# The matmuls of a folded convolution stream their moving operand column by column, and the SiLU behind them writes contiguously

### What does this kernel compute?

```python
xi, z = jnp.split(x @ in_w.T, 2, axis=-1)
xc = _silu(_dwconv2d(jnp.transpose(xi, (0, 3, 1, 2)), conv_w, conv_b))
x_hw = xc.reshape(Bn, C, L)                                # rows of the image, one after the other
x_wh = jnp.transpose(xc, (0, 1, 3, 2)).reshape(Bn, C, L)   # columns of the image
xs = jnp.stack([x_hw, x_wh, x_hw[..., ::-1], x_wh[..., ::-1]], axis=1)
proj = jnp.einsum('bgcl,gdc->bgdl', xs, xproj_w)
...
dts = jax.nn.softplus(jnp.einsum('bgrl,gcr->bgcl', dtr, dt_w) + dt_b[None, :, :, None])
ys = _selective_scan(xs, dts, -jnp.exp(Alog), Bs, Cs, Dp)
```

### What was edited?

All five matmuls of the convolution get their moving operand through a rearranged view, width outside and height inside, so that neighbouring columns of the stream lie 18 elements apart in `X1P` and 16 apart in `X1Q`. The result stands in PSUM in column order, and the SiLU reads and writes contiguously. The zero matmul ahead of the convolution is gone; the others of its kind stay.

```diff
+        def by_columns(t):
+            return t.rearrange("p h w -> p w h")
...
             step_weights()
-            keep_warm(1)
             pe.wait_ge(cw_ready, 2)
             pe.wait_ge(ld_small, 16)
             pe.wait_ge(rows_zero, 5)
             pe.wait_ge(x1_ready, 1)
             conv = bank(B_CONV)[:, 0:L]
-            pe.matmul(conv, CW[0:HALF, 5, :], step_window(5)[0:HALF], start=True, stop=False)
+            pe.matmul(conv, CW[0:HALF, 5, :], by_columns(step_window(5)[0:HALF]), start=True, stop=False)
             pe.wait_ge(x1_ready, SH)
             for s in range(3):
-                pe.matmul(conv, CW[:, s, :], step_window(s), start=False, stop=False)
+                pe.matmul(conv, CW[:, s, :], by_columns(step_window(s)), start=False, stop=False)
             pe.wait_ge(x1q_ready, 2)
-            pe.matmul(conv, CW[:, 3, :], X1Q[:, :, :], start=False, stop=True).then_inc(conv_done, 1)
+            pe.matmul(conv, CW[:, 3, :], by_columns(X1Q[:, :, :]), start=False, stop=True).then_inc(conv_done, 1)
...
             act.wait_ge(conv_done, 1)
-            act.activation(XK[:, :].rearrange("p (w h) -> p h w", h=HH), bank(B_CONV)[:, 0:L].rearrange("p (h w) -> p h w", h=HH), ACT.Silu,
+            act.activation(XK[:, :], bank(B_CONV)[:, 0:L], ACT.Silu,
                            bias=col(CONVB)).then_inc(xk_ready, 1)
```

### What does the profiler show before the change?

How to read it: one execution, slowest core, us unless ns; L and a number is a source line. 1 busy time by engine, 2 the same in 40 slices (tenths; PEclk the granted TensorE clock), 3 DMA queues, 4 the chain that set the end, 5 groups by cost and what they waited for, 6 DMA issues and landing times.

```text
span 75.6 us, 1329 instructions; the slowest of 8 cores (74.5 to 75.6 us)
## 1 busy us (share of the span) xinstructions
PE 66.0 (87%) x444; PEld 43.3 (57%) x444; DVE 56.8 (75%) x107; ACT 49.0 (65%) x102; POOL 24.9 (33%) x49
## 2 busy tenths in 40 slices
PE   5997496779999999996999979979999998997940
PEld 2344473544464577773885747848885774755510
DVE  4437856998699096889999999999997288269720
ACT  1565399899632627999899995969941468229500
POOL 7930035864998423080000013234312005003200
PEclk9999999999999999999999999999999999999999
DMA  0879999910000000034441000000000000000001
GB/s 3 230 92 282 275 328 206 258 27 9 0 0 0 4 9 0 0 74 104 104 104 35 0 0 0 0 4 9 0 0 0 0 0 0 0 0 0 0 0 35
DMA packets 2902, 4.14 MB, mean 55 GB/s; under 512 B 880, under 2 KB 2448, under 8 KB 2768
## 3 DMA queue, kind: packets, MB, share of 16 engines
q1 hardware_dynamic: 2704, 4.00, 21.4%
q10 hardware_dynamic: 192, 0.06, 0.4%
HBM read 3.21 MB, written 0.07 MB: 43 GB/s over the span
## 4 chain that ended last, share of the span: by engine, by line
PE 49%; issue 12%; DVE 11%; ACT 10%; DMA 7%; POOL 3%; SPq 3%; POOLq 1%; DVEq 0%
DMA SELPH<-in_selph 7%; PE PSUM L637 7%; PE PSUM L516 5%; DVE HST L1150 4%; PE PSUM L485 4%; PE PSUM L839 3%; PE PSUM L793 3%; PE PSUM L615 3%; PE PSUM L821 3%; PE PSUM L504 2%; PE PSUM L476 2%; PE PSUM L597 2%; DVE MN L1193 2%; PE PSUM L831 2%; DVE HC L1161 2%
## 5 line engine op out<-in xcount | busy, mean ns | idle before, releaser
L1150 DVE TENSOR_TENSOR_SCAN HST<-DA,DBX 128x512 f32<-128x512 f32 x10 | 12.4, 1236 | 0.5 <-ACT DA L950 0.3
L1083 DVE TENSOR_TENSOR MB<-PSUM,WX 128x1024 f32<-128x1024 f32 x9 | 10.8, 1223 | 2.6 <-ACT WX L872 2.2
L637 PE MATMUL PSUM<-HC,WIDE 128*128 128x256 f32 x40 | 10.2, 382 | 0.0
L615 PE MATMUL PSUM<-BC,SELBC 128*128 128x256 bf16 x40 | 6.8, 273 | 1.4 <-DVE DBX L1136 0.5
L637 PEld LDWEIGHTS PSUM<-HC,WIDE 128*128 128x128 f32 x40 | 6.9, 190 | 1.0 <-DVE HC L1166 0.2
L1136 DVE TENSOR_TENSOR DBX<-PSUM,U 128x512 f32<-128x512 f32 x10 | 6.7, 665 | 0.0
L333 POOL TENSOR_TENSOR HS<-AB,HS 64x256 f16<-64x256 f32 x7 | 4.6, 673 | 5.7 <-DVE HS L1074 5.4
L433 PE MATMUL PSUM<-WARM 128*128 128x512 bf16 x14 | 5.5, 506 | 0.9 <-POOL WARM L309 0.9
L872 ACT ACTIVATE WX<-PSUM 128x512 f32<-128x512 f32 x9 | 5.3, 596 | 1.3 <-PE PSUM L476 1.3
L1161 DVE TENSOR_TENSOR HC<-HST,PSUM 128x512 f32<-128x512 f32 x9 | 6.1, 675 | 0.0
L615 PEld LDWEIGHTS PSUM<-BC,SELBC 128*128 128x128 f16 x40 | 3.4, 97 | 4.5 <-DVE HC L1161 1.2
(11 more groups left out here) (197 smaller groups left out, 148.2 us busy)
## 6 DMA issues: line engine op xcount, KB each, us to landing
WIDE<-in_wide SPq DMA_DIRECT2D x1, 1216.0 KB, 9.5
SMALLW<-in_small SPq DMA_DIRECT2D x1, 416.0 KB, 11.1
DTG<-DT SPq DMA_DIRECT2D x6, 64.0 KB, 2.0
U<-UP SPq DMA_DIRECT2D x6, 64.0 KB, 2.0
SELBC<-in_selbc SPq DMA_DIRECT2D x1, 256.0 KB, 10.4
FIRST<-in_first SPq DMA_DIRECT2D x1, 252.0 KB, 3.3
SELXY<-in_selxy SPq DMA_DIRECT2D x1, 192.0 KB, 4.7
SELPH<-in_selph SPq DMA_DIRECT2D x1, 192.0 KB, 5.6
```

The lines of the kernel that those rows point to most:

```text
L615: mm = pe.matmul(bank(to)[:, j * L:(j + 1) * L], SELBC[:, SJ * t + SU * u + j, :], scan_order(BC[:, g, :], g), start=True, stop=True)
L637: mm = pe.matmul(to, WIDE[:, W_SUMC if g < NG else W_SUMH, :], scan_order(HC[:, n % 2, j, :], g), start=(n == 0 and j == 0), stop=last)
L1083: dve.tensor_tensor(MB[:, t % M_RING, :, :], bank(HAT_BANKS[t % 2] + 1, 2).rearrange("p (c n) -> p c n", c=NC2), WX[:, t % 2, :].unsqueeze ...
L1150: dve.tensor_tensor_scan(HST[:, i, :, :].rearrange("p s n -> p (s n)"), DA[:, n % DA_RING, :, :].rearrange("p s n -> p (s n)"), DBX[:, i, ...
```

### How fast was the old version?

| what | us |
|---|---|
| median of 3 runs | 77.69 (77.22 to 77.84) |
| the profiled execution | 77.36 |
| its span on the slowest core (all cores: 74.5 to 75.6) | 75.6 |
| TensorE matmul busy | 66.0 (87%) |
| VectorE busy | 56.8 (75%) |
| ScalarE busy | 49.0 (65%) |
| GpSimd busy | 24.9 (33%) |

### Faster or slower?

The edit cost 2.6% of the run time.

| kernel | median us | lowest to highest |
|---|---|---|
| before, in the same comparison | 77.45 (4 runs) | 77.10 to 77.84 |
| after | 79.41 (4 runs) | 79.12 to 79.53 |

The ratio of after to before is 1.0256, with a 95% interval of 1.0218 to 1.0294: slower by 2.0 us. The profiled execution of after took 79.53 us, with a span of 77.7 us on its slowest core, core 0.

A forecast was written before the change was run, and what follows sets the result against it. The prediction took a chain without slack, TensorE's zero and convolution matmuls then ScalarE's SiLU, to set the end. It summed 77.69 - 0.32 (zero matmul) - 0.23 (SiLU), strided reads free, to about 77.15 us, range 76.7 to 78.2.

The forecast's parts named there:

- a microsecond in this stretch reaches the end nearly whole: Zero matmul, convolution matmuls on TensorE (25.93 to 28.82 us), then SiLU: a chain without slack that sets the end.
- leaving out the zero matmul saves 0.32 us: TensorE ahead of the convolution: removing the zero matmul lets the convolution start earlier; about 0.3 us off.
- the contiguous SiLU takes 0.23 us less: ScalarE after the convolution: scattering SiLU takes 0.70 us, a contiguous one of the same size 0.474 us.
- the third: Convolution's strided reads on TensorE: a float32 pass's doubled time per column hides the 64 or 72 byte jump, no cost.
- The term put at zero: Cost of the strided read in the convolution's float32 passes on TensorE, assumed hidden; called the weak term.
- strongest rival: Convolution on TensorE: stride halves the rate of ten passes, adding 2.15 us, 79.3 us; slower by over 1% got 0.21.

### Why was the prediction wrong?

The main cause of the measured outcome is that TensorE reads float32 columns 64 or 72 bytes apart at half its pace. A float32 matmul of 256 columns is two passes, and the convolution has ten. Behind the first pair each pass took about 0.44 us instead of 0.22 to 0.23, at full clock. The ten passes together grew from 2.57 to 4.70 us on the chain. With nothing but the read order put back, which leaves out the turn of the image, the kernel took 76.88 us instead of 79.41 (ratio to the kernel before 0.9932 instead of 1.0256).

The prediction was 77.15 us in a range of 76.7 to 78.2; 79.41 us was measured. Point by point:

- That a microsecond in this stretch reaches the end nearly whole: right. From the first scan to the end all cores took 41.6 us, before and after.
- That leaving out the zero matmul saves 0.32 us, with the convolution starting earlier: right. The kernel before without it took 76.85 us against 77.22, with an interval of 0.13 to 0.56 us for the difference.
- That the contiguous SiLU takes 0.23 us less: right, 0.47 us where the scattered one took 0.70.
- The step that failed is the third: a float32 pass spends twice the time per column of a 16-bit pass, and the prediction took it that this slack hides the jump. The reasoning compared two paces of the array, 0.84 and 0.42 ns per column (0.215 and 0.107 us over 256). It had no number for how fast the operand can be fetched. The runs gave it: 1.7 to 1.9 ns per column once columns lie 16 bytes or more apart, twice the time of a contiguous float32 column. The slack covers a distance of 8 bytes (0.227 us per pass against 0.217), and at 12 bytes a pass already takes 0.338 us. The term put at zero measured +2.13 us (4.70 - 2.57).
- The prediction's own strongest rival, a halved rate at +2.15 us and 79.3 us in total, is the mechanism that happened. The side on which it lies, slower by over 1%, was given 0.21, though the only row on scattered access, the SiLU's store, spoke for it. Its term was sized well: 2.15 us against 2.13. That its total lies so near 79.41 us is in part luck: it started from 77.69 us, while the kernel before had 77.45 in the comparison, and it holds nothing for the clock. Its 0.215 us per pass is also less than the chain gives (0.45 / 2 = 0.225 us, or 2.57 / 10 = 0.257 over all ten); the added time per pass came out at 0.21 us all the same.
- One cost stood in no term: a fall of TensorE's granted clock to one half that sets in during the slow passes, in 17 of 32 core records (4 executions of 8 cores). It stretched two untouched projection matmuls from about 0.44 to 0.85 us each and held up the softplus by 0.85 to 1.05 us on those cores.

The sum closes. On cores whose clock stayed up, from the start of the convolution to the end took 51.21 to 51.29 us against 49.35 to 49.43 before. That is +1.9 us, which is 2.13 for the passes less 0.23 for the SiLU. The zero matmul gives back 0.32, so such a kernel would be slower by some 1.5 us. The measured median difference is 1.96 us; the slowest core sets the time. In all four executions the core with the longest span is one whose clock fell (77.3 to 77.7 us), and the longest span of a core whose clock stayed up is 0.3 to 0.7 us shorter. That the remaining 0.4 us is this fall is inferred from these records; no run held the clock up on every core with the slow passes in the convolution.

The fall was seen only with the column-order reads in the convolution: 17 of 32 core records with them, 8 of 32 with them and the zero matmul, none of 80 in the row-order version, none of 80 in the kernel before without the zero matmul, and none of 152 in the kernel before. But not every run of slow passes brings it: added behind the last matmul of the kernel before, in groups of 2.6 to 2.9 us with contiguous reads between most of them, they left the clock at 1.00 on all eight cores. What more it takes than slow passes, and why only some cores fall, is open.

### What carries over to other kernels?

Turning data by the access pattern of a matmul's moving operand was not free here: price it by the bytes between neighbouring columns, with 16 bytes or more at 0.43 to 0.48 us per pass of 256 columns, times two passes per float32 matmul, times the number of matmuls that read this way. Here one scattered store cost 0.23 us once while the scattered reads cost 0.21 us in each of ten passes, so a turn belongs where the data pass once. When a rival hangs on a fetch rate that no row shows, give it a larger chance than the comfort of a slack argument suggests.

### What did the runs show of the hardware that was not expected?

- The pace of the column-order reads does not follow TensorE's clock: the two passes of the convolution's last matmul take 0.86 us at a granted clock of 0.50 and 0.87 at 1.00, while two row-order passes go from 0.45 to 0.85 us.
- Float16 suffers sooner than float32: 16 bytes between columns cost a factor of 4.2 (0.447 against 0.107 us), and 8 bytes a factor of 2.1.
- The granted clock fell to 0.50, on core 0 from about 28.6 to 32.0 us of the profiled execution, while the records show TensorE busy without a gap, on some cores and not on others of the same execution. On all five core records with a fall whose timelines were kept (four of the changed kernel, one with the zero matmul back), the column-order passes of the convolution were running when it fell.
